# Attention with image tokens: context laid out in contiguous pieces, key chunks of 512 columns

### Which function is being tuned?

```python
# x (4,256,160), context (4,1601,256): 1597 text tokens and 4 image tokens; 20 heads of 8
q = heads(x @ W_q);  k_t = heads(text @ W_k);  v_t = heads(text @ W_v)
probs_t = softmax(q @ k_t.T * 8**-0.5)                  # b h s t
text_out = probs_t @ v_t
k_ip = heads(ip @ W_k_ip);  v_ip = heads(ip @ W_v_ip)
qsem = l2norm(probs_t @ text)                           # b h s 256
fused = q @ k_ip.T * 8**-0.5 + 0.5 * (qsem @ l2norm(ip).T)
probs_ip = softmax(fused) * spatial_mask
out = (text_out + probs_ip @ v_ip) @ W_out + b_out + x
```

### Which lines change?

The host lays out both forms of the context so that each DMA reads one contiguous stretch per partition: `rows` with the 13 slots of a partition side by side (the last one, with its second copy of the tail and its zeros, filled by the host), and `columns` piece by piece, the two halves of 128 channels side by side within a piece. The pieces are 256, 256, 256, 256, 512 and 125 columns. The key chunks (K_CUT) and the maxima's chunks (M_CUT) become 512 columns wide, the last 125 and 61. Both queries, and the order of the first chunks on TensorE, ScalarE and VectorE, are moved.

```diff
--- before.py
+++ after.py
@@ -34,12 +34,15 @@
 SOFT = DH ** -0.5
 Q_SCALE = 32.0 * SOFT
 S_SCALE = 2.0 ** -10
+TEXT = 1597
+CONTEXT = 256
+PIECES = ((0, 256), (256, 512), (512, 768), (768, 1024), (1024, 1536), (1536, 1661))
 P_SHIFT = 14 * LN2
 
 
-def xattn(nc, ctx, ctxT, first_in, keys_in, query_in, values_in, image_in, output_in, bout, out):
+def xattn(nc, rows_laid, columns_laid, first_in, keys_in, query_in, values_in, image_in, output_in, bout, out):
     S, C = out.shape
-    T, E = ctx.shape[0] - IP, ctx.shape[1]
+    T, E = TEXT, CONTEXT
     NE = E // P
     MG = 2
     CG = C // MG
@@ -55,9 +58,9 @@
     T_TAIL = (NT - 1) * P
     TK = T + 64
     assert TAIL <= 64 and T_TAIL + STACK == TK
-    KC = 416
+    KC = 512
     K_CUT = [slice(c, min(c + KC, TK)) for c in range(0, TK, KC)]
-    MC = 400
+    MC = 512
     M_CUT = [slice(c, min(c + MC, T)) for c in range(0, T, MC)]
     NCH = len(K_CUT)
     WIDE = 512
@@ -99,7 +102,7 @@
             assert at == width
             return [tile] + views
 
-        cT_raw = sb("cT_raw", [P, NE, TK], F32)
+        cT_raw = sb("cT_raw", [P, NE * TK], F32)
         c_rows = sb("c_rows", [P, NT, E], F32)
         first_sb, wk_first, ip_cols, col_sb = bundle("first_sb", first_in, (NE, QUAD * DH), (NE, IP), (1, 6))
         keys_sb, wk_rest = bundle("keys_sb", keys_in, (NE, C - QUAD * DH))
@@ -167,7 +170,15 @@
 
         first_landed, keys_landed, query_landed, values_landed, image_landed, output_landed, bout_landed = (sem(n) for n in (
             "first_landed", "keys_landed", "query_landed", "values_landed", "image_landed", "output_landed", "bout_landed"))
-        C_CUT = [slice(c, c + KC // 2) for c in range(0, 2 * KC, KC // 2)] + K_CUT[2:]
+        C_CUT = [slice(*piece) for piece in PIECES]
+        assert C_CUT[-1].stop == TK and tuple(rows_laid.shape) == (P, NT * E) and columns_laid.shape[0] == E * TK
+
+        def context(e, tokens):
+
+            piece = next(cut for cut in C_CUT if cut.start <= tokens.start and tokens.stop <= cut.stop)
+            at = NE * piece.start + e * (piece.stop - piece.start) - piece.start
+            return cT_raw[:, at + tokens.start:at + tokens.stop]
+
         cT_in = [sem(f"cT_in{i}") for i in range(len(C_CUT))]
         rows_in = [sem(f"rows_in{h}") for h in range(3)]
 
@@ -205,11 +216,11 @@
         def stages_of(text):
             return [tuple(int(w) if w.isdigit() else w for w in stage.split()) for stage in text.split(",")]
 
-        PE_ORDER = stages_of("""k0 0, k1 0, norms, k0 1, q 0, q 1, k0 2, m 0 0, m 0 1, k0 3, k1 1, m 0 2, m 0 3, v 0, turn 0, s 0, s 1, k1 2,
-            v 1, k1 3, v 2, s 2, v 3, s 3, v 4""")
-        ACT_ORDER = stages_of("""k0 0, k1 0, k0 1, q 0, q 1, k0 2, k0 3, rows 0, rows 1, k1 1, v 0, s 0, k1 2, s 1, v 1, k1 3, rows 2, v 2, s 2,
+        PE_ORDER = stages_of("""k0 0, norms, k1 0, q 1, q 0, k0 1, m 0 0, k0 2, k0 3, m 0 1, k1 1, m 0 2, m 0 3, v 0, turn 0, s 0, s 1,
+            k1 2, v 1, k1 3, v 2, s 2, v 3, s 3, v 4""")
+        ACT_ORDER = stages_of("""k0 0, k1 0, q 1, q 0, k0 1, k0 2, k0 3, rows 0, rows 1, k1 1, v 0, s 0, k1 2, s 1, v 1, k1 3, rows 2, v 2, s 2,
             v 3, s 3, v 4, read 0""")
-        DVE_ORDER = stages_of("""k0 0, k1 0, norms, weights, k0 1, q 0, q 1, k0 2, m 0 0, m 0 1, k0 3, m 0 2, m 0 3, parts 0, k1 1, turned 0, v 0,
+        DVE_ORDER = stages_of("""norms, k0 0, weights, k1 0, q 1, q 0, m 0 0, k0 1, k0 2, k0 3, m 0 1, m 0 2, m 0 3, parts 0, k1 1, turned 0, v 0,
             rows 1, k1 2, lo 0 0, v 1, k1 3, v 2, rows 2, lo 0 2, v 3, v 4, lo 0 3, m 1 0, m 1 1, m 1 2, m 1 3, parts 1, turned 1""")
         POOL_ORDER = stages_of("""const 1, const 2, power, unit, identity, scale 0, rows 0, const 3, const 4, lo 1, first 0, first 1,
             values 1""")
@@ -392,16 +403,13 @@
         @block.sync
         def _(sp):
             def columns_load(i):
-                cut = slice(C_CUT[i].start, min(C_CUT[i].stop, T))
-                sp.dma_start(cT_raw[:, :, cut], ctxT.rearrange("(e p) t -> p e t", p=P)[:, :, cut]).then_inc(cT_in[i], 16)
-                if i == len(C_CUT) - 1:
-                    sp.dma_start(cT_raw[:, :, T:TK], ctxT.rearrange("(e p) t -> p e t", p=P)[:, :, T - 64:T]
-                                 ).then_inc(cT_in[i], 16)
+                cut = C_CUT[i]
+                sp.dma_start(cT_raw[:, NE * cut.start:NE * cut.stop],
+                             columns_laid[E * cut.start:E * cut.stop].rearrange("(p c) -> p c", p=P)).then_inc(cT_in[i], 16)
 
             def rows_load(h):
                 s = ROW_SLOTS[h]
-                full = slice(s.start, min(s.stop, NT - 1))
-                sp.dma_start(c_rows[:, full, :], ctx[full.start * P:full.stop * P, :].rearrange("(s p) c -> p s c", p=P)
+                sp.dma_start(c_rows[:, s, :].rearrange("p s c -> p (s c)"), rows_laid[:, s.start * E:s.stop * E]
                              ).then_inc(rows_in[h], 16)
 
             for i in range(len(C_CUT)):
@@ -409,10 +417,6 @@
             sp.dma_start(values_sb[:], values_in).then_inc(values_landed, 16)
             for h in range(3):
                 rows_load(h)
-
-            sp.wait_ge(pool_init, 1)
-            for at in (0, 64):
-                sp.dma_start(c_rows[at:at + TAIL, NT - 1, :], ctx[T_TAIL:T, :]).then_inc(rows_in[2], 16)
 
             def stack_rows(stack, quad, r, part):
 
@@ -438,9 +442,7 @@
 
         @block.gpsimd
         def _(pool):
-            nc.gpsimd.memset(c_rows[:, NT - 1, :], 0.0).then_inc(pool_init, 1)
-
-            nc.gpsimd.memset(half_pow[:], -0.5)
+            nc.gpsimd.memset(half_pow[:], -0.5).then_inc(pool_init, 1)
             nc.gpsimd.memset(q_stack[:, 1:QUADS, :], 0.0).then_inc(q_zero, 1)
             nc.gpsimd.memset(max_cols[:], 0.0)
             nc.gpsimd.memset(aug[:, 0, :, ONE0:ONE0 + 1], X_SCALE)
@@ -560,7 +562,7 @@
                                             scale=K_SCALE)
 
             def rows(h):
-                act.wait_ge(rows_in[h], 16 if h < 2 else 48)
+                act.wait_ge(rows_in[h], 16)
                 for n, slots in row_pieces(h):
                     last = nc.scalar.activation(aug[0:n, 0, slots, X0:X0 + E], c_rows[0:n, slots, :], ACT.Copy,
                                                 scale=X_SCALE)
@@ -889,10 +891,10 @@
                         continue
                     if weights is wk_stack and i == 1:
                         unread(2)
-                    pe.wait_ge(cT_in[i], 16 if i < len(C_CUT) - 1 else 32)
+                    pe.wait_ge(cT_in[i], 16)
                     for e in range(NE):
                         last = nc.tensor.matmul(dst[:, cut.start - start:cut.stop - start], weights[:, e, :],
-                                                cT_raw[:, e, cut], start=(e == 0), stop=(e == NE - 1))
+                                                context(e, cut), start=(e == 0), stop=(e == NE - 1))
                 return last
 
             def k0(c):
@@ -911,7 +913,7 @@
                 slots, rows, dst = v_slots(i)
                 for s in range(slots.start, slots.stop):
                     for e in range(NE):
-                        last = nc.tensor.matmul(dst[:, s - slots.start, :], cT_raw[:, e, s * P:s * P + rows],
+                        last = nc.tensor.matmul(dst[:, s - slots.start, :], context(e, slice(s * P, s * P + rows)),
                                                 wv_ip[:, e, :], start=(e == 0), stop=(e == NE - 1))
                 return last
 
@@ -1160,6 +1162,22 @@
         return np.concatenate(np.split(np.asarray(w), w.shape[0] // rows), axis=1)
 
 
+    assert ctx.shape[1] == TEXT + IP and E == CONTEXT
+    slots = -(-TEXT // P)
+
+    def context_rows(c):
+
+        laid = np.zeros((slots * P, E), np.float32)
+        laid[:TEXT] = c[:TEXT]
+        start = (slots - 1) * P
+        laid[start + 64:start + 64 + tail] = c[start:TEXT]
+        return laid.reshape(slots, P, E).transpose(1, 0, 2).reshape(P, slots * E)
+
+    def context_columns(c):
+
+        columns = np.concatenate([c[:TEXT].T, c[TEXT - 64:TEXT].T], axis=1).reshape(E // P, P, TEXT + 64)
+        return np.concatenate([columns[:, :, a:b].transpose(1, 0, 2).reshape(-1) for a, b in PIECES])
+
     Wq = np.asarray(L0_xattn_W_q)
     half_c = C // 2
     own_head = (channel_head[:, None] == np.repeat(np.roll(np.arange(HEADS), 1), IP)[None, :]).astype(np.float32)
@@ -1172,8 +1190,8 @@
         b, half = divmod(core, halves)
         rows = slice(half * P, (half + 1) * P)
         arrays = {
-            "ctx": ctx[b],
-            "ctxT": ctx[b].T,
+            "rows": context_rows(ctx[b]),
+            "columns": context_columns(ctx[b]),
             "first": np.concatenate([by_rows(Wk[:, :QUAD * DH], P), by_rows(ctx[b, -IP:].T, P), columns], axis=1),
             "keys": keys_in,
             "query": np.concatenate([by_rows(Wq, half_c), by_rows(x[b, rows].T, half_c)], axis=1),
```

### What did one profiled run look like?

One profiled execution on the slowest core, in us unless ns is written; L12 is line 12 of the kernel. 1 busy time (PEld: TensorE's weight loads), 2 busy tenths in 40 slices (PEclk: granted clock), 3 DMA queues, 4 the chain that ended last, 5 costly groups with the idle time before them and its releaser, 6 DMA issues.

```text
span 146.1 us, 3213 instructions; the slowest of 8 cores (144.6 to 146.1 us)
## 1 busy us (share of the span) xinstructions
PE 138.3 (95%) x1291; PEld 107.9 (74%) x1291; DVE 94.4 (65%) x177; ACT 88.7 (61%) x178; POOL 52.9 (36%) x61
## 2 busy tenths in 40 slices
PE   7889979999999899999999999999999999999982
PEld 7686657775777577787787787877877888888761
DVE  0025796599786888976785876867777745062652
ACT  3033659980396696876767868849849763740240
POOL 5714793542005061161341530720711610618110
PEclk9999999999999999999999999999999999999999
DMA  4899611066600000000000000000000000000000
GB/s 86 159 269 311 232 35 27 5 168 171 170 0 2 4 0 0 4 2 0 4 0 0 4 0 0 0 4 0 0 4 0 2 4 0 0 4 0 0 2 22
DMA packets 5693, 6.22 MB, mean 43 GB/s; under 512 B 1427, under 2 KB 5086, under 8 KB 5678
## 3 DMA queue, kind: packets, MB, share of 16 engines
q1 hardware_dynamic: 5150, 5.57, 14.2%
q10 hardware_dynamic: 528, 0.44, 1.4%
HBM read 4.55 MB, written 0.08 MB: 32 GB/s over the span
## 4 chain that ended last, share of the span: by engine, by line
PE 77%; DVE 11%; DMA 5%; ACT 3%; issue 2%; SPq 0%; DVEq 0%
PE val_ps L1037 22%; PE val_ps L1038 19%; PE val_ps L1040 18%; DMA cT_raw<-in_ctxT 5%; DVE mx L735 5%; PE sc_ps L1005 4%; PE val_ps L894 3%; PE max_ps L971 3%; DVE p_lo L313 2%; PE sc_ps L894 2%; PE max_ps L914 1%; ACT aug L565 1%; DVE aug L660 1%; DVE k_stack L676 1%; PE val_ps L980 1%
## 5 line engine op out<-in xcount | busy, mean ns | idle before, releaser
L1037 PE MATMUL val_ps<-aug,p_hi 128*128 128x269 f16 (+1 forms) x260 | 71.8, 279 | 0.6 <-DVE p_lo L313 0.5
L1038 PE MATMUL val_ps<-aug,p_hi 128*128 128x269 f16 (+1 forms) x260 | 71.4, 278 | 0.0
L1040 PE MATMUL val_ps<-aug,p_lo 128*128 128x269 f16 x240 | 66.7, 278 | 0.0
L585 ACT ACTIVATE p<-sc_ps 128x1024 f32<-128x1024 f32 (+1 forms) x40 | 34.8, 870 | 15.3 <-PE sc_ps L1005 15.3
L735 DVE TENSOR_REDUCE mx<-max_ps 128x2 f32<-128x1024 f32 (+2 forms) x30 | 33.9, 1131 | 13.6 <-PE max_ps L971 8.7
L587 ACT ACTIVATE p_hi<-sc_ps 128x1024 f16<-128x1024 f32 (+1 forms) x40 | 34.8, 870 | 0.0
L319 POOL COPY aug<-v_parts 128x208 f16<-128x208 f16 (+2 forms) x21 | 11.5, 549 | 60.7 <-PE val_ps L1038 60.7
L1037 PEld LDWEIGHTS val_ps<-aug,p_hi 128*128 128x128 f16 (+1 forms) x260 | 25.3, 97 | 7.9 <-issue 1.0
L1038 PEld LDWEIGHTS val_ps<-aug,p_hi 128*128 128x128 f16 (+1 forms) x260 | 25.5, 98 | 3.8
L1040 PEld LDWEIGHTS val_ps<-aug,p_lo 128*128 128x128 f16 x240 | 23.4, 98 | 4.2
L313 DVE TENSOR_TENSOR p_lo<-p,p_hi 128x1024 f16<-128x1024 f32 x20 | 24.5, 1225 | 2.4 <-ACT p_hi L587 2.1
(11 more groups left out here) (135 smaller groups left out, 138.2 us busy)
## 6 DMA issues: line engine op xcount, KB each, us to landing
c_rows<-in_ctx SPq DMA_DIRECT2D x3, 512.0 KB, 9.8
cT_raw<-in_ctxT SPq DMA_DIRECT2D x4, 208.0 KB, 7.0
k_stack<-k_hi SPq DMA_DIRECT2D x8, 103.8 KB, 2.4
cT_raw<-in_ctxT SPq DMA_DIRECT2D x1, 416.0 KB, 8.5
k_stack<-k_lo SPq DMA_DIRECT2D x4, 103.8 KB, 2.4
image_sb<-in_image SPq DMA_DIRECT2D x1, 400.5 KB, 3.9
cT_raw<-in_ctxT SPq DMA_DIRECT2D x1, 349.0 KB, 8.5
values_sb<-in_values SPq DMA_DIRECT2D x1, 228.0 KB, 9.0
```

The source lines that it names most:

```text
L585: nc.scalar.activation(p_32[0:n, :, s0:s0 + k, :].rearrange("p a s q -> p a (s q)"), src, ACT.Exp, bias=P_SHIFT, scale=S_SCALE)
L1037: nc.tensor.matmul(acc, hi, x_hi, start=(s == 0), stop=False)
L1038: last = nc.tensor.matmul(acc, hi, x_lo, start=False, stop=(s == NT - 1))
L1040: nc.tensor.matmul(acc, p_lo[:, par, a, s, :], x_hi, start=False, stop=False)
```

### What were the times without the change?

| | before |
|---|---|
| median of 3 runs | 147.43 us |
| profiled execution | 147.86 us |
| its span, slowest core (core 3) | 146.1 us |
| spans of cores 0 to 7 | 145.6, 144.6, 145.0, 146.1, 145.3, 144.6, 145.7, 145.1 us |
| mean granted TensorE clock of the cores | 0.993 to 1.000 |
| TensorE matmuls busy, core 3 | 138.3 us (95%) |
| VectorE busy | 94.4 us (65%) |
| ScalarE busy | 88.7 us (61%) |
| SyncE's and ScalarE's DMA queue (q1) | 5150 packets, 5.57 MB |
| chain that ended last, by engine | PE 77%, DVE 11%, DMA 5%, ACT 3%, issue 2% |

### What did the forecast say?

TensorE was taken as the bound, so savings came from its idle gaps before the first value products: 1.24 + 0.4 = 1.6 us, of which 1.5 us was taken off, giving 145.9 us, range 145.0 to 147.0 us.

### What happened to the run time?

New time over old: 1.0102, so slower.

The kernel takes 149.01 us (median of 20 runs) where the kernel before takes 147.34 us in the same comparison: a ratio of 1.0102, with a 95% interval of 1.0083 to 1.0122. It is slower by 1.67 us. I had predicted 145.9 us, with a range of 145.0 to 147.0 us.

The account below looks back on a forecast made before the run.

Parts of the forecast that it names:

- no part of the head loop is changed: Head loop: TensorE, busy all 70 us from 60 to 130 us, sets the end; only an earlier start of value products counts.
- VectorE would finish the maximum of the first pair earlier: Before the loop, at the maximum's turning and q_max: TensorE's gaps of 0.43 and 0.37 us shrink by about half, 0.4 us.
- moving keys ahead counts nothing in the sum: First stage: second keys left for after the maximum fall from 829 to 637 columns, only moving TensorE work ahead; no gain counted.
- this stretch TensorE's: From 21.63 to 31.82 us, before the first value products: TensorE sets their start, being busy 10.09 of 10.19 us.
- contiguous stretches bring the pieces earlier: Context loads: one stretch per partition lengthens packets from 832 B to 2 KB and more, removing the wait for the second piece.
- the whole 1.24 us gap in front of the second piece: TensorE's wait on the slowest core, ending at 7.88 us, for the second piece of transposed context: expected to go, 1.24 us.
- the larger first pieces land later: Start of first stage: 256 KB for 208 KB arrives later, delaying conversions; 0.8 us more, 148.2 us; chance of slower 0.07.

### Why was the prediction wrong?

**The main cause of the slowdown** is the width of the chunks in which the maxima of the pairs 1 to 3 are taken, 512 columns in place of 400. These maxima are taken inside the head loop. VectorE's reduction of a full chunk of scores of two heads grew from 0.98 to 1.23 us, the next product on TensorE into the same banks waits for it, and TensorE's gaps in the loop grew from 0.98 to 2.22 us. The loop grew by 1.39 us in the mean of the cores, from 107.85 to 107.87 us on each to 109.22 to 109.28. Put into the kernel before alone, those chunks made it 1.0% slower (ratio 1.0101) with the loop at 109.24 us; with chunks of 400 put back into the changed kernel, it was level with the kernel before (ratio 0.9993) with the loop at 107.86 us.

**The step that failed** was the sentence that no part of the head loop is changed, from which it followed that only the start of the loop could move. The constant for the maxima's chunks looked like a part of the first stage, since it stands beside the one for the key chunks; but the function that hands out a chunk uses it for all pairs below 4. I read the stretch from 60 to 130 us, which has no gaps before and after, and left out the stretch from 32 to 60 us, where the pairs 1 to 3 are taken and where TensorE already waited for VectorE's reductions (0.26 and 0.23 us). Those two small gaps, and a chunk's product that may come only after the reduction ahead, were the warning.

The Trainium skill, "VectorE: DVE Perf Modes", section "The perf-mode tier table (the rule you actually need)", says that `tensor_reduce` has one rate only, wherever its operand lies. By that its time must grow with the columns, and the trace agrees: 1024 elements are 1.28 times 800, and 1.23 us is 1.26 times 0.98.

**That VectorE would finish the maximum of the first pair earlier, for about 0.4 us,** failed too. The two waits of TensorE for it, before the product that turns the maximum and before the first scores, were 0.43 + 0.37 = 0.80 us before and are 0.39 + 0.47 = 0.86 us after. With the maxima's chunks at 400 and everything else changed they are 0.65 + 0.47 us, so for this pair the wider chunks did help: from the second piece's product to the first value product it is 24.24 us with them and 24.33 without, on cores that had waited for that piece, about 0.1 us. Wide chunks for pair 0 alone, with 400 for the pairs 1 to 3, were not tried.

**That moving keys ahead counts nothing in the sum** was mis-sized: keys of the later heads that were made behind the first maximum (829 columns, now 637) are made ahead of it. Their first two chunks have 1024 columns in place of 832, and all of them stand before that maximum is turned. From the second piece's product to the first scores it is 14.25 us after (7.03 to 21.28) against 13.75 us before (7.88 to 21.63), each on a core that had waited for the second piece and then for no other transfer: 0.50 more. Behind it TensorE has less to do, 9.48 us busy in place of 10.09, but the stretch only shrank from 10.19 to 9.99 us, since TensorE now waits 0.51 us at its end for GpSimd, which copies the first head's value columns. GpSimd in turn waits for VectorE's part of the values and VectorE for ScalarE's, and ScalarE was busy for 9.54 of those 10.19 us. So 0.50 was paid and 0.20 came back, 0.30 us net. I had called this stretch TensorE's because it was busy for 10.09 us of it, and had not looked at how close the others stood. The timeline ahead of the first value product, GpSimd of core 3 before:

```profile
29.95 1.17 POOL L326 COPY aug<-v_parts 128x72 f16<-128x72 f16 x1 [1.49 <-DVE v_parts L660]
31.06 0.50 POOL L319 COPY aug<-v_parts 128x144 f16<-128x144 f16 x1
```

and of core 2 after, with the passes of ScalarE and VectorE that it waits for:

```profile
28.52 0.61 ACT L577 ACTIVATE v_parts<-val_ps 128x492 f16<-128x492 f32 x1
29.16 0.67 DVE L662 SCALAR_TENSOR_TENSOR v_parts<-val_ps,v_parts 128x492 f16<-128x492 f32 x1 [1.01 <-ACT v_parts L577]
29.89 1.17 POOL L337 COPY aug<-v_parts 128x72 f16<-128x72 f16 x1 [0.91 <-DVE v_parts L662]
31.00 0.51 POOL L330 COPY aug<-v_parts 128x144 f16<-128x144 f16 x1
```

This pair of copies ends at 31.56 us before and 31.51 after, and the value products start at 31.82 and 31.77: however early TensorE is done, they wait for the copies.

**That contiguous stretches bring the pieces earlier** held. With the maxima's chunks at 400 in both, reading the same pieces and rows from arrays in plain order took 148.87 us against 147.96 (0.8% more by the ratios to the kernel before), and TensorE on the slowest core waited 1.23 us for the second piece. But I had taken the whole 1.24 us gap in front of the second piece, which the slowest core showed before, as the gain. That profiled execution took 147.86 us, 0.5 us over the median of 147.34, and the gap differs from core to core and run to run: 0.80 us on one core after, 1.16 on a second core before, none on several others. In the mean of the eight cores the second piece's product starts at 6.92 us before and 6.76 after, only some 0.15 us earlier. The slowest core's second piece came at 7.88 us before and 6.77 after, yet that core then waited 0.49 us for the query weights at 10.34 us, and came to its first scores 15.01 us behind the second piece, where the others took 14.14 to 14.25. The gain was further spent on the 0.30 us above and, as far as one execution each shows, on larger first pieces (256 columns for 208): read in plain order these bring the second piece's product to 7.32 us in the mean, 0.41 us later than before. How the rest divides between the sizes of the pieces and their order was not tried.

The Trainium skill, "DMA: Bandwidth & Descriptors", section "Why small descriptors are slow (HBM only)", tells of a fixed cost of some three cycles per packet, beside one cycle for 32 bytes. As an estimate from that page, packets of 1 KB would cost 35 cycles each and packets of 2 KB 67, some 4% less per byte. The trace agrees in direction: in the mean of the eight cores the packets of the queue that carries the context took 13.9% of the 16 engines' span with the long packets and 14.2% with the short, 2% less, though single cores overlap (14.3% and 14.0% on core 2). The difference at the start is larger, 117 against 92 GB/s in the first of 40 slices in the mean. SyncE's issuing of the six loads of columns (2.75 against 3.50 us on core 2) may be part of it; what it is stays open.

**What came true only in its direction, by chance:** the one way to a slower kernel that I named was that the larger first pieces land later, with 148.2 us. It is not what happened: in the mean of the eight cores the first piece's product starts at 4.71 us before and 4.73 after, the second's at 6.92 and 6.76, and the value products at 31.01 and 31.04.

### What carries over to other kernels?

Before a size constant is judged by the stage that it stands in, look up every use of it, and look at the profile there; here chunks of 512 columns, which gave about 0.1 us in the first stage, cost 1.4 us in the loop, because they lengthened a VectorE pass past the room between two fixed places. Where two engines hand one buffer back and forth, look at the longest chunk and not at the sum: here four even chunks (3.92 us of reductions for each pair) left TensorE waiting for them for 0.49 us over the three pairs, and three full ones with a short rest (3.98 us) for 1.74. And before work is moved from a stretch where one engine is busy for 99% of the time, look at the next busiest: with ScalarE at 94% only 0.20 of 0.61 us came back.

### What did the runs show that I had not expected?

- Once the first maximum stands ahead of the third key chunk, the queries must stand ahead of the second: with them put back behind it (and the maxima's chunks at 400) the kernel took 149.27 us against 147.96, and TensorE waited 1.22 us for VectorE to convert them. In the kernel before, with a key chunk between the queries and that maximum, there is no such wait.
- The head loop's length is nearly the same on all cores of an execution (107.85 to 107.87 us before, 109.22 to 109.28 after), while its start differs by 1.5 us from core to core (30.33 to 31.82 us before). The slowest core of one execution is thus a poor measure of a gap in the first stage, and the loop's length a good one of a change in the loop.
- In the profiled execution of the kernel with chunks of 400 (149.03 us, over its median of 147.96) the slowest core waited 1.37 us for its key weights, after 0.29 us for context: a late transfer of weights can hold the first stage as well as one of context.
